# Layer 3's opening and soft mixture: four passes over two sequences against one line over eight

### What is the reference?

```python
        B, N, D = x.shape
        _, E, S = mu.shape
        xn = _layernorm(x, ln_gamma, ln_beta)
        x_unit = _l2norm(xn, axis=-1)
        mu_unit = _l2norm(mu, axis=0)
        logits = jnp.einsum('bnd,des->bnes', x_unit * scale, mu_unit)
        dispatch = jax.nn.softmax(logits, axis=1)
        combine = jax.nn.softmax(logits.reshape(B, N, E * S), axis=-1).reshape(B, N, E, S)
        slot_in = jnp.einsum('bnd,bnes->besd', xn, dispatch)
        h = jax.nn.gelu(jnp.einsum('besd,edh->besh', slot_in, w1) + b1[None, :, None, :], approximate=False)
        slot_out = jnp.einsum('besh,ehd->besd', h, w2) + b2[None, :, None, :]
        out = jnp.einsum('besd,bnes->bnd', slot_out, combine)
        return out
...
    xn = _layernorm(x, axis=-1)
    s = _L3_attn_ref(xn, ...)
    g = _silu(_L3_ffn_ref(xn, ...))
    x = x + s * g
```

### Which lines change?

One program per engine now runs over all eight sequences, without a barrier until the end, each step of a sequence a fixed number of slots behind the one that it needs, with buffers for two sequences in turn. PSUM banks are taken and given back by counts. Four experts are stacked in one matmul of 128 rows; a mask, applied by POOL, keeps each expert's own slots. The second layer normalisation takes its variance from that of the first (v / (v + eps) + eps), on POOL, and its statistics on DVE are gone. The norm of mu is now a power of -0.5 of 256 columns on POOL, where it was a square root on ACT and a reciprocal on DVE. The combine weights are divided after the last matmul and not before. The products of the heads come at the end, and each load has a semaphore of its own.

```diff
-        for b in range(B):
-            T.wait_ge(k.m3_slotc.sem, at + b + 1)
-            for e in range(H):
-                x = k.mm(k.bank(4 * b + 3)[0:32, e * 16:(e + 1) * 16], k.w1s[:, e, :],
-                         k.slotT[:, b, e * 16:(e + 1) * 16])
-            x.then_inc(*k.m3_h.up())
-        for b in range(B):
-            T.wait_ge(k.m3_gelu.sem, at + b + 1)
-            for e in range(H):
-                x = k.mm(k.bank(4 * b + 2)[:, e * 16:(e + 1) * 16], k.w2s[:, e, :],
-                         k.hs[:, e, b * 16:(b + 1) * 16])
-            x.then_inc(*k.m3_o.up())
-        for b in range(B):
-            T.wait_ge(k.m3_ob.sem, at + b + 1)
...
+        def hidden(b):
+            k.m3_emptied_of(T, 1, "slots", b)
+            if b == 0:
+                T.wait_ge(k.m3_experts.sem, 64)
+            to = take(6)
+            for g in range(4):
+                m = k.mm(to[:, g * P:(g + 1) * P], k.w1s[:, g, :],
+                         k.lanes_m[b % 2]["slotT"][:, g // 2 * P:(g // 2 + 1) * P])
+            filled(m, 6, "hidden", b)
+
+        def slot_out(b):
+            T.wait_ge(k.m3_hm.sem, b + 1)
+            to = take(7)
+            for g in range(4):
+                m = k.mm(to[:, g // 2 * P:(g // 2 + 1) * P], k.lanes_m[b % 2]["g"][:, g, :], k.w2s[:, g, :],
+                         start=(g % 2 == 0), stop=(g % 2 == 1))
+            filled(m, 7, "slot_out", b)
...
+        directions()
+        for s in k.m3_slots():
+            if 0 <= s - 1 < SEQS:
+                slot_logits(s - 1)
+            if 0 <= s - 2 < SEQS:
+                combine_turn(s - 2)
+            if 0 <= s - 3 < SEQS:
+                outputs(s - 3)
+            if 0 <= s - 1 < SEQS:
+                token_logits(s - 1)
+            if 0 <= s - 1 < SEQS:
+                opened_rows(s - 1)
+            if 0 <= s - 1 < SEQS:
+                dispatch_turn(s - 1)
+            if 0 <= s - 1 < SEQS:
+                slots(s - 1)
+            if 0 <= s - 2 < SEQS:
+                slot_out(s - 2)
+            if 0 <= s < SEQS:
+                units(s)
+            if 0 <= s - 1 < SEQS:
+                hidden(s - 1)
...
+        def divide(b):
+            j, tot = b % 2, k.m3_rows[b % 2]["tot"]
+            k.m3_emptied_of(V, 2, "token_logits", b)
             k.step(V.reciprocal(tot, tot))
+            k.m3_filled_by(V, 0, "outputs", b)
+            k.after(V, k.m3_th, b - 1)
+            V.tensor_tensor(k.lanes_m[j]["f"], k.bank(0).rearrange("p (t d) -> p t d", d=D),
+                            tot.unsqueeze(2).broadcast_to([P, TPB, D]), ALU.mult).then_inc(*k.m3_emptied[0].up())
+
+        def gate(b):
+            t = k.lanes_m[b % 2]
+            V.wait_ge(k.m3_th.sem, b + 1)
+            k.stt(k.gate3[:, b * TPB:(b + 1) * TPB, :], t["th"], 1.0, t["f"], ALU.add, ALU.mult).then_inc(*k.m3_gt.up())
...
+        for s in k.m3_slots():
+            if 0 <= s - 3 < SEQS:
+                dispatch_scale(s - 3)
+            if 0 <= s - 2 < SEQS:
+                total(s - 2)
+            if 0 <= s - 3 < SEQS:
+                token_max(s - 3)
+            if 0 <= s < SEQS:
+                moments(s)
+            if 0 <= s - 2 < SEQS:
+                unit_rows(s - 2)
+            if 0 <= s - 1 < SEQS:
+                scale(s - 1)
+            if 0 <= s - 6 < SEQS:
+                gate(s - 6)
+            if 0 <= s - 1 < SEQS:
+                gamma(s - 1)
+            if 0 <= s - 4 < SEQS:
+                slot_bias(s - 4)
+            if 0 <= s - 2 < SEQS:
+                slot_max(s - 2)
+            if 0 <= s - 3 < SEQS:
+                combine_copy(s - 3)
+            if 0 <= s - 4 < SEQS:
+                divide(s - 4)
...
+        def gelu(b):
+            k.m3_filled_by(A, 6, "hidden", b)
+            k.m3_filled_by(A, 7, "slot_out", b - 2)
+            for g in range(4):
+                m = A.activation(k.lanes_m[b % 2]["g"][:, g, :], k.bank(6)[:, g * P:(g + 1) * P], ACT.Gelu,
+                                 bias=k.b1s[:, g:g + 1])
+            m.then_inc(*k.m3_emptied[6].up())
...
+        for s in k.m3_slots():
+            if 0 <= s - 2 < SEQS:
+                open_copy(s - 2)
+            if 0 <= s - 2 < SEQS:
+                dispatch_copy(s - 2)
+            if 0 <= s - 2 < SEQS:
+                combine(s - 2)
+            if 0 <= s - 2 < SEQS:
+                slots_copy(s - 2)
+            if 0 <= s - 1 < SEQS:
+                units_copy(s - 1)
+            if 0 <= s - 2 < SEQS:
+                gelu(s - 2)
+            if 0 <= s - 1 < SEQS:
+                dispatch(s - 1)
+            if 0 <= s < SEQS:
+                square(s)
+            if 0 <= s - 4 < SEQS:
+                tanh(s - 4)
...
+        def second_power(b):
+
+            j, r = b % 2, k.m3_rows[b % 2]
+            v, r2 = k.mv[:, j * TPB:(j + 1) * TPB, 1], r["r2"]
+            done()
+            small(G.tensor_tensor(r2, r["r"], r["r"], ALU.mult))
             G.wait_ge(k.pool.sem, k.pool.n)
...
+            small(G.tensor_tensor(r2, r2, v, ALU.mult))
+            G.wait_ge(k.pool.sem, k.pool.n)
+            small(k.ts(r2, r2, 1e-5, None, ALU.add, eng=G))
+            G.wait_ge(k.pool.sem, k.pool.n)
+            small(G.tensor_tensor(r2, r2, k.minus_half[:, 0:TPB], ALU.pow), k.m3_rr)
+
+        def beta(b):
+            x = k.lanes_m[b % 2]["xn"]
+            done()
+            G.wait_ge(k.m3_xg.sem, b + 1)
+            small(G.tensor_tensor(x, x, k.bet[:, :].unsqueeze(1).broadcast_to([P, TPB, D]), ALU.add), k.m3_xb)
+
+        def unit_power(b):
+            r = k.m3_rows[b % 2]
+            done()
+            if b == 0:
+                m = k.mu_scratch[:, 1, :]
+                k.m3_emptied_of(G, 7, "directions")
+                small(G.tensor_tensor(m, m, k.minus_half[:, 0:1].broadcast_to([P, 256]), ALU.pow), k.m3_length)
+                G.wait_ge(k.m3_length.sem, 1)
+            G.wait_ge(k.m3_ss.sem, b + 1)
+            k.after(G, k.m3_xu, b - 1)
+            small(k.ts(r["ru"], r["ss"], 1e-24, None, ALU.max, eng=G))
+            G.wait_ge(k.pool.sem, k.pool.n)
+            small(G.tensor_tensor(r["ru"], r["ru"], k.minus_half[:, 0:TPB], ALU.pow))
+            G.wait_ge(k.pool.sem, k.pool.n)
+            small(k.ts(r["ru"], r["ru"], k.mscale[:, 0:1], eng=G), k.m3_ru)
+
+        def own_expert(b):
+            g = k.lanes_m[b % 2]["g"].rearrange("p (a c) s -> p a c s", a=2)
+            done()
+            k.m3_emptied_of(G, 6, "hidden", b)
+            small(G.tensor_tensor(g, g, k.own[:, :, :].unsqueeze(1).broadcast_to([P, 2, 2, P]), ALU.mult), k.m3_hm)
...
+        k.fill(k.own[:, :, :], 0.0)
+        for e in range(4):
+            for c in range(2):
+                k.fill(k.own[32 * e:32 * e + 32, c, 64 * c + 16 * e:64 * c + 16 * e + 16], 1.0)
+        for s in k.m3_slots():
+            if 0 <= s < SEQS:
+                first_power(s)
+            if 0 <= s - 1 < SEQS:
+                unit_power(s - 1)
+            if 0 <= s - 3 < SEQS:
+                own_expert(s - 3)
+            if 0 <= s < SEQS:
+                second_power(s)
+            if 0 <= s < SEQS:
+                beta(s)
+        done()
 
...
     def layer3(self):
         k = self
-        for c in range(CHUNKS):
-            k.open_layer(c, k.nT3[:, B * c:B * c + B, :], 0)
-            if c == 0:
-                k.layer3_products()
-            k.soft_mixture(c)
-            k.meet()
+        k.m3_pe()
+        k.m3_dve()
+        k.m3_act()
+        k.m3_pool()
+        k.meet()
         k.heads_pe()
         k.heads_dve()
         k.heads_act()
...
-    r["L3_b1T"], r["L3_b2T"] = a["L3_ffn_b1"].T, a["L3_ffn_b2"].T
+    r["L3_b1T"] = a["L3_ffn_b1"].reshape(4, P).T
+    r["L3_b2T"] = np.repeat(a["L3_ffn_b2"], 16, axis=0).reshape(2, P, D).transpose(1, 0, 2)
```

More of the change, by code:

```diff
@@ L34, in up, with again @@
         return self.sem, by
+    def again(self):
+        self.base, self.n = self.base + self.n, 0
+        return self
 def view(ap, dims, offset=0):
@@ L2281, in layer3_prepare @@
+        k.own, k.mu_scratch = k.sb("own", [P, 2, P]), k.sb("mu_scratch", [P, 2, 256])
         both = k.acc.rearrange("p (two h) t d -> p two (h t) d", two=2)
         k.wv3, k.wo3 = both[:, 0, :, :], both[:, 1, :, :]
[L2283 to L2288, removed]
@@ L2297, in layer3_prepare @@
-        k.m3_o, k.m3_ob, k.m3_oT, k.m3_so, k.m3_out = (
-            Count(nc, n) for n in ("m3_o", "m3_ob", "m3_oT", "m3_so", "m3_out"))
+        k.m3_mom, k.m3_r, k.m3_norm, k.m3_gt = (n.again() for n in (k.moments, k.rstds, k.scaled, k.gated))
+        k.m3_rr, k.m3_xg, k.m3_xb = (Count(nc, n) for n in ("m3_rr", "m3_xg", "m3_xb"))
+        k.m3_sq, k.m3_ss, k.m3_ru, k.m3_xu, k.m3_mx, k.m3_ms = (
+            Count(nc, n) for n in ("m3_sq", "m3_ss", "m3_ru", "m3_xu", "m3_mx", "m3_ms"))
+        k.m3_ds, k.m3_hm, k.m3_th = (Count(nc, n) for n in ("m3_ds", "m3_hm", "m3_th"))
@@ new lines, in layer3_prepare @@
+        k.m3_mu, k.m3_length, k.m3_muload, k.m3_gamma, k.m3_experts, k.m3_products = (
```

(285 more changed lines are left out.)

256 lines of the change are left out of this document (22 added, 234 removed).

### Where does the old version spend its time?

How to read it: one execution, slowest core, us unless ns; L and a number is a source line. 1 busy time by engine, 2 the same in 40 slices (tenths; PEclk the granted TensorE clock), 3 DMA queues, 4 the chain that set the end, 5 groups by cost and what they waited for, 6 DMA issues and landing times. The chain is left out here.

```text
span 3488.7 us, 58230 instructions
## 1 busy us (share of the span) xinstructions
PE 3189.1 (91%) x20742; PEld 2493.5 (71%) x20742; DVE 2552.8 (73%) x5471; ACT 1702.3 (49%) x3928; POOL 826.1 (24%) x665
## 2 busy tenths in 40 slices
PE   5999998888888799998577999999999999999998
PEld 4777674545445577786456888888888888888887
DVE  4878776775858545455443788888888888888888
ACT  2545542121212244433343566666666666666666
POOL 2111001010000200000100334444444444444443
PEclk9999998989989889989677999999999999999999
DMA  2001101000000000001100000000000010000000
GB/s 51 2 4 49 49 1 46 1 0 1 1 1 1 1 1 1 1 1 35 39 0 1 9 15 20 21 21 21 21 21 11 19 21 14 20 21 21 21 1 25
DMA packets 43461, 52.99 MB, mean 15 GB/s; under 512 B 8678, under 2 KB 27177, under 8 KB 43177
## 3 DMA queue, kind: packets, MB, share of 16 engines
q1 hardware_dynamic: 36082, 45.32, 5.2%
q10 hardware_dynamic: 7094, 3.94, 0.5%
HBM read 38.50 MB, written 10.75 MB: 14 GB/s over the span
## 5 line engine op out<-in xcount | busy, mean ns | idle before, releaser
L70 PE MATMUL banks<-scratch 128*128 128x128 f32 (+3 forms) x3584 | 699.8, 324 | 2.6 <-ACT scratch L2865 2.6
L70 PE MATMUL banks<-nT,w 128*128 128x512 f32 x1184 | 587.5, 615 | 53.6 <-DVE hidden L1594 35.5
L70 PEld LDWEIGHTS banks<-scratch 128*128 128x128 f32 x3584 | 471.4, 192 | 64.9 <-issue 60.3
L70 PEld LDWEIGHTS banks<-scratch,tb 128*128 128x128 f32 x2560 | 357.0, 192 | 102.2 <-issue 61.7
L70 PE MATMUL banks<-scratch,tb 128*128 128x128 f32 x2560 | 369.0, 275 | 0.0
L2930 POOL TENSOR_TENSOR scratch<-scratch,aT 128x1024 f32<-128x1024 f32 x128 | 359.1, 2806 | 4.5 <-DVE aT L2752 4.5
L70 PEld LDWEIGHTS banks<-nT,w 128*128 128x128 f32 x1184 | 205.3, 196 | 214.5 <-issue 146.8
L78 DVE SCALAR_TENSOR_TENSOR scratch<-scratch,tb 128x512 f32<-128x512 f32 (+3 forms) x512 | 340.1, 706 | 8.4
L78 DVE SCALAR_TENSOR_TENSOR scratch<-tb,nn,banks 128x512 f32<-128x512 f32 (+3 forms) x512 | 267.8, 544 | 76.7 <-PE banks L70 72.5
L2752 DVE TENSOR_TENSOR aT<-banks,turn 64x1024 f32<-64x1024 f32 x256 | 312.9, 1222 | 5.7
L2922 POOL TENSOR_TENSOR scratch<-backwards,nn 128x512 f32<-128x512 f32 x128 | 133.3, 1042 | 773.5 <-ACT nn L2842 773.5
(11 more groups left out here) (394 smaller groups left out, 5512.6 us busy)
## 6 DMA issues: line engine op xcount, KB each, us to landing
tb<-head_rows SPq DMA_DIRECT2D x32, 512.0 KB, 7.2
turn<-head_turns SPq DMA_DIRECT2D x64, 128.0 KB, 2.7
head_turns<-loads SPq DMA_DIRECT2D x16, 256.0 KB, 2.9
head_turns<-rotation SPq DMA_DIRECT2D x16, 256.0 KB, 3.0
xs<-in_x SPq DMA_DIRECT2D x8, 256.0 KB
w<-in_L_Wqk SPq DMA_DIRECT2D x16, 128.0 KB, 2.1
out<-xs SPq DMA_DIRECT2D x8, 256.0 KB, 2.3
w<-in_L_w1T SPq DMA_DIRECT2D x1, 1280.0 KB, 9.4
```

Source lines behind the costliest of these rows:

```text
L70: return self.T.matmul(out, lhsT, rhs, start=start, stop=stop, skip_group_check=True)
```

### How fast was the old version?

| what | value |
|---|---|
| median of 3 runs | 3489.22 us (3480.53 to 3489.5) |
| the profiled execution | 3490.4 us, span 3488.7 us |
| mean granted TensorE clock of the core | 0.941 |
| PE busy | 3189.1 us, 91% |
| DVE busy | 2552.8 us, 73% |
| ACT busy | 1702.3 us, 49% |
| POOL busy | 826.1 us, 24% |

### What was expected?

The stage was taken to be bound by a loop between sequences: 17 us each, 136 for eight, with filling and draining 170, with the power about 205, 65 less than before; forecast 3424 us, between 3375 and 3458.

### Faster or slower?

Run time went down by 2.7%.

The kernel after takes 3393.32 us (median of 4 runs, 3384.83 to 3397.09) against 3487.75 us before in the same comparison: a ratio of 0.973, with a 95% interval of 0.9707 to 0.9753. The profiled execution has a span of 3391.0 us.

The account below looks back on a forecast made before the run.

Parts of the forecast that it names:

- The place of the gain: From layer 3's first opening to the heads' first matmul, 270.5 us before; its saving was claimed as the whole kernel's saving.
- the sign: Whole kernel: faster by over 0.3% with chance 0.94, within 0.3% with 0.03, slower with 0.03.
- the range: Whole kernel: a time between 3375 and 3458 us, around the forecast of 3424 us.
- the overlap: In the stage, eight sequences follow each other instead of four chunks walked serially; 170 us before the power is added.
- what sets the pace: In the stage, the loop between successive sequences' slot logits, closed by fixed PE, ACT and DVE orders; 17 us a sequence.
- the pace of the line: Time per sequence in the stage: 17 us, so 136 us for eight sequences.
- links and handovers: In the loop, five links (scale, two transpositions, two evictions) at 1.1 us each and some ten handovers of about 0.3 us.
- four priced links: In the loop: four matmuls of 617 ns, maximum 1.2 us, two exponentials of 0.7, eight slot matmuls of 439 ns; 8.6 us.
- filling and draining: At the start and end of the line of eight sequences: about 14 and 20 us more.
- The power on POOL: On the first sequence's path, 256 columns block everything else; perhaps 30 to 55 us if price grows by column, likelier than mostly fixed.
- The way to a slower end: In the stage, fixed orders block each other, a turn takes 30 us; stage 325 us with the power, kernel 3545 us.

### Why was the prediction right, and which of its terms were too large?

**What caused the gain.** Mainly the order: with the steps of different sequences interleaved (the line), the eight sequences follow each other every 13.1 us, where a pair of them took about 63 us side by side. With all else of the changed kernel kept and only the order set back to two sequences side by side, the kernel took 3536.27 us instead of 3393.32, and was slower than the kernel before (3477.67 us beside it). In the stage's own time: 270.6 us before; 238.8 us with only the experts stacked by four; 134.6 us with the whole change but the norm of mu by a root; 174.0 us with the change as it is. Taken in this sequence, stacking gave 31.8 us, the line with the smaller savings (second statistics, barriers, the division moved) 104.2 us, and the power of 256 columns took 39.4 us back. The smaller savings were not tried one by one. With only the order set back the stage took 320.1 us, so the order is worth up to 320.1 - 174.0 = 146.1 us. That includes waits which only the pairwise order has, since the changed kernel gives two sequences one set of PSUM banks. TensorE's waits for banks add up to 21.6 us in one pair; if all of them were on the path and fell away in all four pairs, the stage would by this estimate still take 234 us, 60 us more than in the line. The split between order and banks was not tried beyond that.

**The place of the gain: right.** The forecast took the stage's saving for the saving of the whole, because the heads behind it only start when it ends. The stage fell by 96.6 us and the span by 97.7 us.

**The forecast of 3424 us was 31 us too high; the sign, the range and the overlap held, what sets the pace only in part.** The stage was put at 205 us and took 174.0. The mis-sized term is the pace of the line, put at 17 us a sequence from a loop of links, from one sequence's slot logits to the next one's; it measured 13.1. One turn of that loop in the timeline of the changed kernel, start and length in us, from one sequence's slot logits to the next one's:

```profile
1741.32 1.94 PE L75 MATMUL banks<-scratch,mu 128*128 128x512 f32 x4
...
1743.29 1.23 DVE L2567 TENSOR_REDUCE m_rows<-banks 128x2 f32<-128x1024 f32 x1 [0.58 <-PE banks L75]
...
1743.69 1.28 ACT L2663 ACT_TABLE_LOAD   x1
...
1744.55 0.17 DVE L88 TENSOR_SCALAR m_rows<-m_rows 128x2 f32<-128x2 f32 x1
...
1744.99 0.69 ACT L2663 ACTIVATE scratch<-banks,m_rows 128x512 f32<-128x512 f32 x1
...
1746.00 1.96 PE L75 MATMUL banks<-mu,scratch 128*128 128x256 f32 x8
...
1746.82 0.88 DVE L88 TENSOR_SCALAR scratch<-scratch,m_rows 128x512 f32<-128x512 f32 x2
...
1747.81 0.60 PE L79 MATMUL banks<-ident,n 128*128 128x128 f32 x4
...
1748.24 1.04 PE L79 MATMUL banks<-ident,scratch 128*128 128x128 f32 x8
...
1749.32 1.02 ACT L2670 ACTIVATE scratch<-banks 128x1024 f32<-128x1024 f32 x1 [0.28 <-PE banks L79]
...
1750.39 1.99 PE L75 MATMUL banks<-scratch 128*128 128x256 f32 x8 [1.11 <-ACT scratch L2670]
...
1752.22 1.05 PE L75 MATMUL banks<-w2s,scratch 128*128 128x128 f32 x8
...
1753.11 0.60 PE L79 MATMUL banks<-ident,moe 128*128 128x128 f32 x4
...
1753.75 0.60 ACT L2646 ACTIVATE scratch<-banks 128x512 f32<-128x512 f32 x1 [0.94 <-PE banks L79]
...
1754.37 1.28 ACT L2682 ACT_TABLE_LOAD   x1
...
1754.44 1.94 PE L75 MATMUL banks<-scratch,mu 128*128 128x512 f32 x4
```

The loop is the one that the forecast named: logits, maximum, exponentials (first of two), scale, transposition, eviction, slot matmuls, then TensorE's next tasks in its fixed order (the second expert map and the transposition of the next sequence), eviction, next logits. It closes in 1754.44 - 1741.32 = 13.12 us. But the loop is not all that sets the pace. TensorE is busy for 11.9 of these 13.1 us (35.78 us in three turns), mostly with steps of other sequences, and its only wait of note is 1.11 us for the eviction ahead of the slot matmuls. The links on DVE and ACT are hidden behind its program: the scaled exponentials are ready at 1747.70, while TensorE is still at other matmuls (the records at 1746.00 and 1747.81), and it turns to them at 1748.24. So the turn is TensorE's own work and one eviction, which the forecast did not add up; that the sum of links came near this was in part luck.

Two sizes in that sum were too large. The eight slot matmuls and four logit matmuls were priced by the mean of a record times their number, 439 and 617 ns, 6.0 us together; here they take 1.99 and 1.94 us, 3.9 us. Records of matmuls overlap, so a mean counts the same time twice; the means have hardly changed in the kernel after (392 and 669 ns). The busy time of the same groups, shared out over eight sequences, was the right price and stood beside it: 18.4 and 15.8 us before, so 2.3 and 2.0 us a sequence. The other 1.9 us are the links and handovers set at 5.5 and 3 us by estimate, with no row beside them: what is left of the loop beside its four priced links (3.93 us of matmuls, 1.23 for the maximum, 1.37 for two exponentials) is 6.6 us and not 8.5, and part of that is TensorE at other sequences' steps. Over eight sequences 3.9 us each are 31 us. The two smaller misses cancel: filling and draining 4 us too high, the power 4 us too low.

**A gain beside the overlap that the forecast did not name: the clock.** For two sequences, 152 or 153 matmul records kept TensorE busy for 31.73 us in a chunk of the kernel with only the experts stacked and for 35.20 us in a pair of the changed kernel with its order set back, both at a granted clock of 0.72, and for 23.9 us in the line (35.78 us for three sequences, times two thirds), at 1.00. At 0.72 TensorE's work alone would thus take 15.9 to 17.6 us a sequence, by estimate, and the line could not turn in 13.1 us: by that estimate 2.8 to 4.5 us of a turn are owed to the clock.

**Filling and draining: about right.** 34 us were forecast beside the eight turns, with no row behind them. With a root in the power's place the stage takes 134.6 us, and eight turns of 13.1 us leave 29.8 us.

**The power on POOL: right.** It was forecast that the price grows with the columns, to between 30 and 55 us, and that everything waits; the sum has 35 us for it (205 less 170). It took 41.13 us, 161 ns a column, where 4 columns take 1.04 us (259 ns a column, with the fixed part in it). Strictly by the column, the 1.09 us that four columns took before would have made 70 us and not the "some 50" of the forecast; the two sizes measured fit 159 ns a column and 0.4 us beside, an estimate from two points. With a root on ACT and a reciprocal on DVE in its place the kernel took 3345.58 us, 0.9614 of the kernel before where the changed kernel is at 0.973, and the stage 39.4 us less. The Trainium skill, "GPSIMD Engine Reference", section "2.1 Instruction dispatch", describes an instruction on POOL as a loop over elements in microcode; the trace agrees as far as the price follows the columns.

**The way to a slower end: real, but not in this kernel.** The forecast's strongest counter-case was that the fixed orders of the engines block each other, at 30 us a sequence and 3545 us in all. The chosen order does not do that (TensorE's only wait of over a microsecond in a turn is 1.11 us for the eviction ahead of the slot matmuls). With the order set back to two sequences side by side the engines do, at 34 us a sequence and 3536.27 us.

### What carries over to other kernels?

Where several independent items go through a long chain of short steps on several engines, read the idle share of the busiest engine in that stage, not of the whole kernel: here a stage with TensorE 64% busy and a clock of 0.70, in a kernel where it is 91% busy, had more to give in its order than in its work. Price a group of matmuls by its busy time shared out over the items, not by a record's mean times the number: four 512-column records with a mean over 600 ns took 1.94 us. Then add up the work of each engine for one item: with 11.9 us of TensorE at a clock of 1.00, no order of this work could turn in less, and the line takes 13.1. And look for the one-off instructions ahead of the first item: a power over 256 columns that only prepares a weight cost more than three whole sequences.

### What did the runs show of the hardware that was not expected?

- A power on POOL costs about 161 ns a column of 128 partitions (41.13 us for 256 columns), while a multiplication of 512 columns there takes 1.27 us.
- TensorE's granted clock stood at 0.50 while the line waited for the power, which is its lower level of 1.2 GHz, and at 1.00, 2.4 GHz, in the line. The first four 512-column records after the wait took 3.78 us, still at 0.50, and the same four in the line 1.94 us. The Trainium skill, "TensorE: Matmul & The Clock Gate", Part 1, puts the level down to how busy TensorE has just been, and this trace agrees: no matmul from 1660 to 1690 us, at 0.50, and TensorE 91% busy from 1743.29 to 1782.67 us, at 1.00.
- Two table loads a sequence (1.28 us each) lie in ACT's program in the line. The Trainium skill, "ScalarE: Activation LUTs", section "What ACT_TABLE_LOAD costs", adds a drain of about 1.38 us to each; here no such gap shows, since the load at 1754.37 starts 0.02 us after the eviction before it ends, and the first exponential 0.02 us after the other load ends (1743.69 + 1.28, and 1744.99); the measured 1.28 us decide. That exponential stands right behind the load, where the maximum that it needs was ready 0.27 us sooner (1744.55 + 0.17).
